# Copies to the opposite partitions issued from ACT's queue instead of SP's, with new order tables

**Profile.** How to read it: one execution, slowest core, us unless ns; L and a number is a source line. 1 busy time by engine, 2 the same in 40 slices (tenths; PEclk the granted TensorE clock), 3 DMA queues, 4 the chain that set the end, 5 groups by cost and what they waited for, 6 DMA issues and landing times.

```text
span 212.1 us, 7032 instructions; the slowest of 8 cores (211.0 to 212.1 us)
## 1 busy us (share of the span) xinstructions
PE 202.0 (95%) x1822; PEld 169.4 (80%) x1822; DVE 156.8 (74%) x434; ACT 125.5 (59%) x305; POOL 105.4 (50%) x170
## 2 busy tenths in 40 slices
PE   5998899999899999999999999999999999999984
PEld 5787688787898787988797887979797897778653
DVE  4768898879799778868776876768857776766454
ACT  5556865565567764876557762855666655544531
POOL 7322615646837776575806584343674524553300
PEclk9999999999999999999999999999999999999999
DMA  3793000002999989989798836696977866460001
GB/s 83 203 288 88 2 0 2 5 0 59 211 238 214 231 180 226 223 184 209 168 216 196 209 90 144 165 223 134 227 166 181 211 131 148 126 151 0 3 3 49
DMA packets 18754, 29.63 MB, mean 140 GB/s; under 512 B 2698, under 2 KB 14492, under 8 KB 18588
## 3 DMA queue, kind: packets, MB, share of 16 engines
q1 hardware_dynamic: 18568, 29.12, 59.0%
q10 hardware_dynamic: 148, 0.07, 0.1%
HBM read 3.49 MB, written 0.52 MB: 19 GB/s over the span
## 4 chain that ended last, share of the span: by engine, by line
PE 77%; DMA 6%; DVE 5%; issue 5%; SPq 3%; ACT 2%; DVEq 1%; POOL 0%; ACTq 0%; POOLq 0%
PE bank L982 13%; PE bank L941 9%; PE bank L967 8%; PE bank L1025 7%; PE bank L968 7%; DMA alpha_b<-in_L_ffn_alpha 4%; PE bank L1000 3%; PE bank L924 3%; PE bank L925 3%; PE bank L926 3%; DMA qk_parts<-halves_of 3%; PE bank L953 2%; PE bank L683 2%; PE bank L672 2%; PE bank L690 2%
## 5 line engine op out<-in xcount | busy, mean ns | idle before, releaser
L1250 POOL TENSOR_TENSOR key_sums<-w_raw 128x256 f32<-128x256 f32 x62 | 44.5, 733 | 27.9 <-ACT w_raw L1114 25.0
L1170 DVE TENSOR_REDUCE nm<-bank 128x2 fp32r<-128x512 f32 x64 | 44.0, 687 | 18.8 <-PE bank L941 11.8
L1114 ACT ACTIVATE w_raw<-bank 128x512 f32<-128x512 f32 x64 | 37.0, 592 | 32.7 <-PE bank L968 31.8
L1244 POOL TENSOR_TENSOR halves_of<-k_sum,halves_of 128x256 fp32r<-128x256 f32 x32 | 23.4, 734 | 32.5 <-ACT halves_of L1129 32.3
L967 PE MATMUL bank<-qk_parts 128*128 128x256 f32 x128 | 33.8, 291 | 0.6 <-DVE x L642 0.3
L1122 ACT CAST qk_parts<-bank 1x256 fp32r<-1x256 f32 x64 | 23.2, 362 | 16.1 <-PE bank L953 14.6
L968 PE MATMUL bank<-qk_parts 128*128 128x256 f32 x128 | 32.5, 281 | 0.0
L982 PE MATMUL bank<-w_raw,v 128*32 128x256 f32 x512 | 31.7, 380 | 0.0
L941 PE MATMUL bank<-qk_parts 128*128 128x256 f32 x128 | 28.5, 304 | 0.7 <-DMA qk_parts<-halves_of 0.5
L967 PEld LDWEIGHTS bank<-qk_parts 128*128 128x128 f32 x128 | 24.1, 189 | 3.3 <-issue 3.0
L982 PEld LDWEIGHTS bank<-w_raw,v 128*32 128x32 f32 x512 | 17.1, 110 | 9.9 <-issue 0.2
(11 more groups left out here) (156 smaller groups left out, 416.8 us busy)
## 6 DMA issues: line engine op xcount, KB each, us to landing
qk_parts<-halves_of SPq DMA_DIRECT2D x64, 256.0 KB, 3.9
qk_parts<-halves_of SPq DMA_DIRECT2D x64, 128.0 KB, 3.7
w_raw<-in_L_attn_W_qkv SPq DMA_DIRECT2D x1, 1536.0 KB, 11.8
x<-in_x SPq DMA_DIRECT2D x4, 128.0 KB, 3.9
wout<-in_L_attn_W_out SPq DMA_DIRECT2D x8, 64.0 KB
out<-x SPq DMA_DIRECT2D x4, 128.0 KB, 2.4
w_raw<-in_L_attn_w_qkv SPq DMA_DIRECT2D x1, 192.0 KB, 4.0
pos<-position_table SPq DMA_DIRECT2D x2, 64.0 KB
```

The source lines that it names most:

```text
L1114: eng.activation(p1[:, t.exp_at, par, :, :], halves(S_BANK[par], S), ACT.Exp, scale=ATTN1_SCALE).then_inc(q["exp_ready"], 1)
L1170: eng.tensor_reduce(nm1[:, t.slot, :, M_ROW[par]], halves(MAX_BANK, S), AX_X, ALU.max, negate=True).then_inc(q["max_ready"], 1)
L1244: eng.tensor_tensor(k_lo[:, t.at], k_sum[:, t.slot, :], k_hi[:, t.at].bitcast(F32), ALU.subtract).then_inc(q["k_lo_ready"], 1)
L1250: eng.tensor_tensor(key_sums[:, t.n // 2 % 2, 2 * (t.n % 2) + par, :], p1[:, t.exp_at, par, 0, :], p1[:, t.exp_at, par, 1, :], ALU.add).th ...
```

**Starting point.**

- time, median of 3 runs: 214.31 us (214.09 to 214.51)
- profiled execution, its own time: 213.77 us
- its span, slowest core: 212.1 us
- spans of the 8 cores: 211.0 to 212.1 us
- granted TensorE clock: 0.999 to 1.0
- busy: PE, DVE, ACT, POOL: 202.0, 156.8, 125.5, 105.4 us
- queue q1: 18568 packets, 29.12 MB

**Reference program.**

```python
qkv = x @ W_qkv + b_qkv                    # x: (32, 256, 128), after layernorm
q, k, v = qkv.reshape(b, s, 3, 16, 64)[:, :, 0..2]
k = k + pos_enc[None, :, None, :]
scores = jnp.einsum('bqhd,bkhd->bhqk', q, k) / 8
attn = softmax(scores, axis=-1)
out = jnp.einsum('bhqk,bkhd->bqhd', attn, v).reshape(b, s, 1024)
x = x + out @ W_out + b_out
```

**Change tried.** The step "cross" moves from SP's function to ACT's, with its waits; "place" stays with SP. All order tables are new: ACT's now has the 32 cross steps, mostly some steps after the rounding of the same pair, SP's lacks them, and the steps of PE, DVE and POOL are in another order, with one more warm-up transposition (`warm.1`) ahead of B0.scores on PE.

```diff
 # attn1_act
+                elif step == "cross":
+                    if t.n == 0:
+                        eng.wait_ge(u["attn1_zeroed"], 3)
+                        eng.wait_ge(u["k_zeroed"], 2)
+                        eng.wait_ge(u["k_selected"], 1)
+                    eng.wait_ge(q["q_hi_ready"], t.n + 1)
+                    eng.wait_ge(q["k_hi_ready"], t.n + 1)
+                    wait(eng, q["scores_ready"], 2 * (t.n - SLOTS + 1))
+                    for par in range(2):
+                        r, o = HALF[par], HALF[1 - par]
+                        eng.dma_start(qk_parts[o, par, t.at, 0:3:2, :].bitcast(F32),
+                                      halves_of[r, t.at, 0:2, :].bitcast(F32)).then_inc(crossed[t.at], 16)
 # attn1_sync
-                if step == "cross":
...
-                elif step == "place":
+                if step == "place":
 # ORDER, a stretch of "act"
-    ... n8.exp1 n9.exp0 b1.values1 n10.turned n9.exp1 n16.split_keys n15.split_queries n10.exp0
+    ... n9.turned n14.split_queries b1.values1 n9.exp0 n13.cross n9.exp1 n10.turned n15.split_queries
+    n16.split_keys n16.split_queries n10.exp0 n17.split_keys n14.cross n11.turned n10.exp1 n11.exp0
 # ORDER, the start of "sp"
-    n0.cross n0.place n1.cross n1.place n2.cross n2.place n3.place n3.cross n4.place n4.cross n5.cross n5.place
+    n0.place n1.place n2.place n3.place n4.place n5.place n6.place n7.place n8.place n9.place n10.place n11.place
```

More of the change, by code:

```diff
@@ L48 @@
     pe="""
[L49 to L78, removed]
@@ L79 @@
-    n25.scores0 n30.queries n25.scores1 n27.max1 n26.turn m11.den m11.weigh0 m11.weigh1 n28.max0 n26.scores0
-    n26.scores1 n31.keys b3.values2 n27.turn n28.max1 m11.project n27.scores0 n27.scores1 n29.max0 n31.queries
-    n28.turn m12.den m12.weigh0 m12.weigh1 n28.scores0 n29.max1 n28.scores1 m12.project n29.turn n30.max0
+    A0.turn warm.5 A0.keys A0.gates warm.2 A1.turn A0.values warm.2 setup.attn0_w A1.keys A2.turn warm.2 setup.tern_sum A1.gates
+    A2.keys A3.turn A1.values A2.gates A2.values setup.tern_turn B0.turn A3.keys B0.queries B0.values warm.1
@@ new lines @@
+    B0.scores B1.turn A3.gates setup.bqkv B1.queries B1.values A3.values B2.turn B0.mix B1.scores B2.queries
+    B0.weigh B2.values setup.bv_rows B1.mix B2.scores C0.turn B1.weigh C0.keys C0.gates B3.turn C0.values
+    B3.queries B3.values B2.mix D0.turn B3.scores C1.turn D0.project B2.weigh C1.keys C1.gates B3.mix E0.turn
+    C1.values B3.weigh n0.keys n0.queries b0.values0 n1.keys D1.turn C2.turn n1.queries n2.keys C2.keys D1.project
+    n3.keys n2.queries b0.values1 n4.keys C2.gates C2.values C3.turn n3.queries n0.max0 n5.keys C3.keys b0.values2
@@ new lines @@
+    n0.max1 n4.queries n6.keys E1.turn C3.gates C3.values n7.keys n0.turn n1.max0 n5.queries b0.values3 D2.turn
+    n1.max1 n0.scores0 n8.keys D2.project n2.max0 n1.turn n0.scores1 n9.keys n6.queries n2.max1 n1.scores0
+    n1.scores1 n3.max0 n10.keys n2.turn m0.weigh0 m0.weigh1 m0.den n3.max1 n2.scores0 n7.queries n4.max0 n3.turn
+    n2.scores1 n11.keys n4.max1 n3.scores0 n8.queries n12.keys E2.turn n4.turn n3.scores1 n5.max0 n9.queries
+    n4.scores0 n4.scores1 n5.max1 m1.weigh0 m1.den m1.weigh1 n6.max0 n5.turn m0.project n10.queries n6.max1
@@ new lines @@
+    n5.scores0 D3.turn n13.keys n7.max0 n5.scores1 n6.turn D3.project n11.queries n7.max1 b1.values0 n14.keys
+    n6.scores0 n6.scores1 n12.queries n8.max0 n7.turn n15.keys m1.project n8.max1 n7.scores0 n7.scores1
+    n13.queries n9.max0 n8.turn m2.den m2.weigh0 m2.weigh1 n9.max1 n8.scores0 n8.scores1 n14.queries n10.max0
+    n9.turn n16.keys b1.values1 n10.max1 n9.scores0 n17.keys n9.scores1 n15.queries n10.turn n11.max0 m3.den
+    m3.weigh0 m3.weigh1 m4.den n11.max1 n16.queries n10.scores0 n10.scores1 n18.keys n12.max0 n11.turn m2.project
@@ new lines @@
+    n17.queries n12.max1 n11.scores0 n11.scores1 b1.values2 n13.max0 n12.turn m4.weigh0 m4.weigh1 n13.max1
+    n12.scores0 n19.keys n18.queries n12.scores1 n13.turn n14.max0 E3.turn m3.project n13.scores0 n14.max1
+    n20.keys n13.scores1 n19.queries n15.max0 n14.turn m5.weigh0 m5.weigh1 m5.den n15.max1 n20.queries n14.scores0
+    n14.scores1 n21.keys n16.max0 n15.turn n21.queries b1.values3 n16.max1 n15.scores0 n15.scores1 n22.keys
+    n17.max0 n16.turn m4.project m5.project m6.weigh0 m6.den m6.weigh1 n17.max1 n23.keys n16.scores0 b2.values0
@@ new lines @@
+    n18.max0 n24.keys n16.scores1 b2.values1 n17.turn n22.queries n18.max1 n25.keys m6.project b0.turn n19.max0
+    n17.scores0 n17.scores1 n23.queries n19.max1 n18.turn m7.den m7.weigh0 m7.weigh1 n18.scores0 n20.max0
+    n18.scores1 b2.values2 n19.turn n24.queries n26.keys n20.max1 m7.project b0.project n21.max0 n19.scores0
+    n25.queries n19.scores1 n27.keys n21.max1 n20.turn m8.den m8.weigh0 m8.weigh1 n22.max0 n20.scores0 n20.scores1
+    b2.values3 n22.max1 n28.keys n26.queries n21.turn m8.project b1.turn n21.scores0 n23.max0 n29.keys n27.queries
@@ new lines @@
+    n21.scores1 n23.max1 n22.turn m9.den m9.weigh0 m9.weigh1 n24.max0 n22.scores0 b3.values0 n22.scores1 n23.turn
+    n24.max1 n30.keys m9.project n25.max0 n23.scores0 n23.scores1 n28.queries n25.max1 n24.turn m10.den m10.weigh0
+    m10.weigh1 n24.scores0 n24.scores1 n26.max0 n29.queries n25.turn b3.values1 n26.max1 m10.project b1.project
+    n27.max0 n31.keys n25.scores0 n25.scores1 n30.queries n27.max1 n26.turn m11.den m11.weigh0 m11.weigh1 n28.max0
+    n26.scores0 b3.values2 n26.scores1 n27.turn n28.max1 m11.project n27.scores0 n31.queries n27.scores1 n29.max0
@@ L82 @@
+    n28.turn m12.den m12.weigh0 m12.weigh1 n29.max1 n28.scores0 n28.scores1 m12.project n30.max0 n29.turn
     m13.weigh0 m13.den m13.weigh1 n30.max1 n29.scores0 n29.scores1 b3.values3 n30.turn n31.max0 m13.project
@@ L87 @@
     A0.turned setup.ffn_v A0.relu A0.square A0.gate A1.turned setup.attn0_w A2.turned A1.relu A1.square A1.gate
-    A2.relu A2.square A3.turned A2.gate B0.turned setup.w1_hi0 setup.w1_hi1 B0.queries setup.w1_hi2 A3.relu
-    A3.square B1.turned B0.values B0.exp0 B0.exp1 B1.queries setup.w1_hi3 setup.tern_turned A3.gate B2.turned
-    B0.mixed B1.values setup.bqkv B1.exp0 B1.exp1 B2.queries setup.w1_hi4 setup.w1_hi5 B2.values B1.mixed
+    A2.relu A2.square A3.turned A2.gate B0.turned setup.w1_hi0 setup.w1_hi1 B0.queries A3.relu A3.square
@@ L91 @@
+    setup.tern_turned B0.values B1.turned B0.exp0 B0.exp1 setup.w1_hi2 setup.w1_hi3 B1.queries A3.gate B1.values
+    B2.turned B0.mixed setup.bqkv setup.w1_hi4 B1.exp0 B1.exp1 B2.queries B2.values B1.mixed setup.w1_hi5
     C0.turned B2.exp0 B2.exp1 C0.relu C0.square C0.gate B3.turned B3.queries B3.values D0.turned B2.mixed
-    C1.turned B3.exp0 B3.exp1 C1.relu C1.square C1.gate B3.mixed E0.high n0.split_queries n0.split_keys C2.turned
-    n1.split_keys D1.turned b0.values0 n1.split_queries C2.relu n2.split_keys n2.split_queries b0.values1
@@ L94 @@
[L94 to L113, removed]
+    C1.turned B3.exp0 B3.exp1 C1.relu C1.square C1.gate B3.mixed E0.high n0.split_queries n0.split_keys n0.cross
@@ new lines @@
+    C2.turned n1.split_keys n1.split_queries D1.turned b0.values0 C2.relu n2.split_keys C2.square n1.cross
+    n2.split_queries n2.cross n3.split_keys n4.split_keys C3.turned n3.split_queries b0.values1 n3.cross
+    n5.split_keys C2.gate C3.relu n4.split_queries C3.square E1.high n4.cross b0.values2 n6.split_keys C3.gate
+    n0.turned n5.split_queries b0.values3 D2.turned n0.exp0 n7.split_keys n1.turned n0.exp1 n1.exp0 n1.exp1
+    n5.cross n6.split_queries n2.turned n6.cross n8.split_keys n2.exp0 n7.split_queries n9.split_keys n3.turned
@@ new lines @@
+    n2.exp1 n3.exp0 n8.split_queries n4.turned n3.exp1 n7.cross n8.cross E2.high n4.exp0 n4.exp1 n9.split_queries
+    n10.split_keys n11.split_keys n9.cross n5.turned n10.split_queries n12.split_keys n5.exp0 D3.turned n5.exp1
+    n6.turned n11.split_queries n10.cross b1.values0 n6.exp0 n11.cross n12.split_queries n7.turned n6.exp1
+    n13.split_keys n7.exp0 n12.cross n14.split_keys n8.turned n7.exp1 n13.split_queries n8.exp0 n8.exp1
+    n15.split_keys n9.turned n14.split_queries b1.values1 n9.exp0 n13.cross n9.exp1 n10.turned n15.split_queries
@@ new lines @@
+    n16.split_keys n16.split_queries n10.exp0 n17.split_keys n14.cross n11.turned n10.exp1 n11.exp0
+    n17.split_queries n15.cross n12.turned b1.values2 n16.cross n11.exp1 n12.exp0 n13.turned n18.split_keys
+    E3.high n18.split_queries n12.exp1 n13.exp0 n17.cross n19.split_queries n19.split_keys n20.split_keys n13.exp1
+    n14.turned n20.split_queries n14.exp0 n18.cross n15.turned n14.exp1 b1.values3 n15.exp0 n15.exp1
+    n21.split_keys n16.turned n19.cross n22.split_keys n21.split_queries n20.cross n16.exp0 b2.values0
@@ new lines @@
+    n23.split_keys n16.exp1 b2.values1 n17.turned n22.split_queries n21.cross n17.exp0 n23.split_queries n17.exp1
+    b0.turned n18.turned n22.cross n18.exp0 n18.exp1 b2.values2 n24.split_keys n25.split_keys n24.split_queries
```

(111 more changed lines are left out.)

**Outcome.** New time over old: 1.0744, so slower.

The changed kernel takes 229.92 us (median of 4 runs, 229.36 to 230.35) against 214.2 us before: ratio 1.0744, 95% interval 1.0723 to 1.0765. It is 15.7 us slower, far outside the predicted range. Left out of all comparisons are three executions in which the cores of one half of the chip showed a much lower granted clock than the others (0.82 to 0.97) and took longer: one of the old tables with the issues on ACT (246.99 us) and two of the kernel before (234.25 and 231.53 us).

A forecast was written before the change was run, and what follows sets the result against it. The prediction took TensorE to bound the attention stage, and summed 214.3 us before, minus 1.3 us at the start, plus 2.0 us of ACT's lateness, to 215.0 us, with a range of 212.0 to 218.5 us.

The forecast's parts named there:

- TensorE bounds the stage and can gain little: Attention stage, 75 to 175 us: TensorE busy 99.9 of 100 us, nothing taken from its work, so little can be won.
- 1.3 us at the start: Start of the attention stage: straight copies no longer stand behind opposite ones on SP, first pair's data complete 1.3 us earlier.
- two issues of 1.2 us in a gap of 1.06 us: ACT's waits for scores: each couple of issues overruns the average gap by 0.14 us, 4.5 us of lateness over 32 pairs.
- under half of it, 2.0 us: Attention stage: of ACT's 4.5 us of lateness, 2.0 us was added to the kernel's time, by freed score banks stopping TensorE.
- The rival that the prediction named: ACT's queue: issue takes 0.397 us, couple 0.8 us fits the gap, time 213.0 us; faster by over 0.2% had chance 0.37.
- ACT was taken to start nothing while it issues: ACT in the attention stage: assumed to start no exponential during an issue; issues of 0.60 us each.
- Other matmuls hide the rest: TensorE in the attention stage: other matmuls cover the part of ACT's 4.5 us lateness beyond the 2.0 us counted.

**Why the prediction was wrong.**

**The cause.** ACT's instruction queue also feeds its exponentials and roundings, and the 64 issues held it for 54.0 us. That they are issued by ACT is the whole of the loss: with the changed kernel's tables and its waits on ACT, and only the issues given to SP, the kernel took 213.24 us, against 229.92 us with the issues on ACT. That is shown. The new tables without any of the step on ACT took 214.84 us, and the old tables with the issues on ACT 234.7 us, against 214.3 us before. How it reaches TensorE is read from the traces: ACT stood idle behind issues for 27.9 us (0.3 us before), and TensorE's waits for ACT rose from 1.2 to 10.2 us, which is nearly all of the rise of its waits, from 6.9 to 16.9 us. No wait of TensorE for a copy is among them. In span, its time without work rose from 10.1 to 20.8 us and its busy time from 202.0 to 208.0 us, the latter in part at a lower clock (below).

**Right: TensorE bounds the stage and can gain little.** It was busy 99.9 of 100 us before the change. The best version with the new tables, the one with waits on ACT and issues on SP, came out 0.41% faster (ratio 0.9959, 0.9939 to 0.9979).

**Wrong, small: 1.3 us at the start.** The prediction took 1.3 us off because the straight copies, to a pair's own partitions, no longer stand behind those to the opposite partitions. On the slowest core their first issue came at 51.03 us in place of 51.75, only 0.7 us earlier, and the last copy of the first pair was complete at 57.56 us in place of 57.68, since its transfer took 5.97 us in place of 5.39. The first row maximum began later on every core, by 0.1 to 2.1 us (at 58.7 us on the slowest, where the slowest before had 57.8). There ACT's own issues held it up (kernel after; start, us, what, idle before):

```profile
53.93 2.81 ACTq L1141 DMA_DIRECT2D qk_parts<-halves_of  x2
56.85 0.47 ACT L1148 ACTIVATE halves_of<-bank,bqkv 128x256 fp32r<-128x256 f32 x1 [2.52 <-issue]
58.05 0.36 PE L925 MATMUL bank<-x_hi,w_hi 128*128 128x256 f32 x1 [0.84 <-DVE halves_of L1187]
```

TensorE waited for what DVE makes out of the rounding that ACT started late. With the same tables and waits and the issues on SP the first row maximum began at 57.2 us on the slowest core.

**Wrong, the step that failed: two issues of 1.2 us in a gap of 1.06 us.** The prediction took an issue on ACT to last 0.60 us, as SP's median, let each couple fall into one of ACT's waits for scores, counted 0.14 us of overrun each, 4.5 us in all, and let under half of it, 2.0 us, reach TensorE. Four things were off.

- *Size.* A median was used where the sum was asked. On ACT the first of two issues took 0.674 us and the second 1.014 us on average, so a couple 1.69 us in place of 1.2 and all 64 took 54.0 us in place of 38. The 0.60 us was read from six issues; for all 64 on SP the median was 0.617 us and the sum 44.9 us, more than 64 times the median, since three of them took 1 to 1.5 us. (They came within 136 us, not 147, and 46 of them between 75 and 175 us, not 44; the sum doesn't use this.) The rival that the prediction named, an issue of 0.40 us on ACT as for one weight load, never appeared: the shortest was 0.597 us.
- *Place.* An average gap was set against an average couple. The steps of the table don't meet like that: ACT stood with nothing handed out for 27.9 us behind issues, up to 4.4 us at a time, where the prediction had 4.5 us of overrun in all: this is the largest miss. Where two pairs' copies followed each other, four issues took 4.41 us in a row.
- *Overlap.* ACT was taken to start nothing while it issues. In the traces the steps handed out ahead of an issue run on beside it, which makes a lone issue cheaper than assumed; what is handed out behind it waits, and a second issue finds nothing left to cover it.
- *Passing on.* "Other matmuls hide the rest" was a guess. The time of the kernel rose by 15.7 us, more than half of the 27.9 us for which ACT stood.

**How the loss grows.** Time of the issues on ACT's queue, summed from the trace of one core, against the kernel's time, all with the new tables and the waits on ACT:

| issues on ACT | their time | ACT idle behind issues | kernel | above 213.24 |
|---|---|---|---|---|
| none | 0 | 0.2 us | 213.24 us | 0 |
| one copy of each pair (32) | 20.1 us | 3.3 us | 215.14 us | 1.9 |
| both copies of every second pair (32) | 27.0 us | 8.2 us | 218.47 us | 5.2 |
| both of all pairs, spread (64) | 40.4 us | 7.8 us | 222.1 us | 8.9 |
| both of all pairs, in couples (64) | 54.0 us | 27.9 us | 229.92 us | 16.7 |

The first 20 us cost a tenth of themselves, since ACT runs what was handed out ahead of a lone issue (in the run with one copy of each pair on ACT, an issue at 110.61 us and a rounding that starts at 110.72 us). From row to row after that, each further microsecond costs about 0.3 to 0.6. Their succession counts: 32 issues in couples cost 5.2 us, 32 single ones 1.9 us. A second issue directly behind the first leaves ACT without work and is also longer on average. Except in the spread run, the loss is about 0.6 of ACT's idle time behind issues. The spread run lost more than that idle time, for a reason of its own: a wait of 2.8 us for a late copy, and a lower clock after it. So how much the number of issues costs by itself, apart from their succession and from late copies, isn't separated by these runs.

**The clock took a part.** Before, the granted clock was 0.999 or 1.0 of the full 2.4 GHz on all cores. After, the slowest core had 0.983 and a span of 228.8 us, core 1 had 0.997 and 223.7 us. On the slowest core (the stretch; its us, then busy PE, PEld, DVE, ACT, POOL with instructions, the clock, DMA share, GB/s):

```profile
50.00:55.00 5.00, 4.51 (x30) 3.70 (x29) 4.21 (x15) 2.80 (x9) 3.16 (x6) 1.00 0.64 161
55.00:60.00 5.00, 3.63 (x26) 3.04 (x25) 2.52 (x10) 1.23 (x4) 1.80 (x4) 1.00 0.88 202
60.00:65.00 5.00, 4.62 (x19) 3.99 (x20) 2.69 (x7) 2.56 (x8) 3.60 (x6) 0.66 0.93 221
```

TensorE was busy only 3.63 of 5 us, and in the next 5 us the clock was 0.66, a part of them at the lower level of 1.2 GHz. Over the span 0.017 of 228.8 us is 3.9 us of full clock missing. The fall came right behind a hole that the issues had made (the rounding delayed by 2.52 us and TensorE's wait of 0.84 us, above), and it is the smaller part: core 1, with 0.997, still took 223.7 us where it had taken 211.0.

**The transfers themselves.** They landed after a median of 3.8 us (straight) and 3.9 us (opposite), before after 3.9 and 3.7 us. The Trainium skill, page "DMA: Bandwidth & Descriptors", section "Issuing engines are not separate DMA queues", says that issuing from several engines at once "will only save the time on the sequencer it takes to initiate the DMA". The trace agrees: the transfers gained nothing. The issue time was taken off SP, whose issues were 3% of the chain before, and put on ACT, whose exponentials and roundings others wait for.

**What stays open.** Why the second issue of a couple is longer on ACT (1.01 us) than on SP (0.76 us) wasn't settled. A collision of the two queues explains little of it by the trace: the 17 second issues on ACT that overlapped one of SP in time took 1.07 us on average, the 15 that didn't 0.95 us; and in the run with one copy of each pair on each queue 31 of ACT's 32 issues overlapped one of SP and took 0.63 us on average. Nor is it known why the new tables do better with the waits on ACT (213.24 us) than without them (214.84 us).

**What to carry to other kernels.**

Before a transfer's issue is moved to an engine that computes, add up the issues in the trace (the sum, not the median times the count) and treat them as work in that engine's in-order queue: an engine that is 60% busy can be full for them when other engines wait for its results. A single short issue behind other work already handed out cost little here (32 of them 1.9 us); two in a row cost more (32 in couples 5.2 us), so keep them on a queue that does nothing else, or put compute steps between them, though that took back only half of the loss here (222.1 us against 229.92) and made a copy late. And a gap of 1.06 us on average is no room for a block of 1.2 us: read the longest block and the steps that wait behind it, not the means.
